# Building a slot table on one Trainium2 core: one-hots with the pair innermost, codes multiplied on VectorE, and one shared group moved behind the experts

## The chip, the cores and the metric

The kernel runs on one core of a Trainium2 chip. The metric is the time of one execution in device microseconds (us). TensorE is called PE here, VectorE DVE, ScalarE ACT, GpSimd POOL and SyncE SP.

## What is computed

A decoder layer over 8192 tokens (128 sequences of 64, width 128): self-attention, cross-attention and a feed-forward part, each added to its input and normalised. The part that matters here is the last one, a mixture of eight experts of width 512, of which each token takes two, beside eight small shared experts that every token takes (together also 512 wide):

```
probs = jax.nn.softmax(logits, axis=-1)
top_v, top_i = jax.lax.top_k(probs, K)
gates = jnp.zeros((T, e), probs.dtype).at[jnp.arange(T)[:, None], top_i].set(top_v)
g = jax.nn.silu(jnp.einsum('td,edf->etf', flat, w1_e))
u = jnp.einsum('td,edf->etf', flat, w3_e)
out_e = jnp.einsum('etf,efd->etd', g * u, w2_e)
routed = jnp.einsum('te,etd->td', gates, out_e).reshape(b, s, d)
...
shared = jnp.einsum('nbsf,nfd->bsd', gs * us, w2_s) / w1_s.shape[0]
return alpha * shared + (1.0 - alpha) * routed
```

## The kernel before

Five programs, one per engine, are written out by hand; what stands earlier in an engine's program runs earlier, and semaphores join the engines. The work has four stages.

Attention (lines 264 to 988) goes through 16 groups of 512 tokens and leaves the rows and columns of the third input in memory, and each token's two best experts in `top_i`.

Routing (lines 998 to 1405) does two things at once. The first is the shared experts for the first `EARLY` = 10 groups, in chunks: a group has four chunks (`FC`), and chunk n on PE is six products into two banks (`up`, lines 1149 to 1154), then eight instructions of `down` for the group before (line 1163). ACT takes the first bank through a Silu (line 1228), DVE multiplies it by the second into `s_hT` (line 1368), and once per group adds the shared result to the rows (`add_shared`, line 1334). ACT and POOL split a group's columns into a high and a low part (`x_high`, line 1208, and `x_low`, line 1118). The second thing is the slot table, laid between the chunks: for each of the 16384 pairs of a token and one of its experts DVE works out a slot (`place_of`, chunks 4 to 9; 128 columns of 128 pairs each), and the table that turns slots into tokens is a sum of products of two one-hots. From chunk `C0` = 10 on, one table chunk of `OC` = 6 pair columns goes with each shared chunk: DVE writes `oh_row` (line 1303, 128 wide per pair) and `oh_blk` (line 1307, 142 wide), ACT multiplies each pair's `oh_blk` by its code into `oh_code` (line 1216), and PE adds six products of `oh_row` and `oh_code` into bank 6 (`table_of`, line 1174), behind the next chunk. The pair is the outermost index of a one-hot, so an operand of a product lies in one piece:

```
nc.vector.tensor_tensor(oh_row[i % 3][:, 0:len(at), :], across(iota_row[:, :], len(at)),
                        over(row[:, at.start:at.stop], P), ALU.is_equal)
```

From chunk `LOOK` = 32 on, DVE reads the table back (`look_back`, lines 1312 to 1327), works out which expert owns a block (`owners`) and the gates (`shares`), and with ACT splits the eight experts' weights into high and low parts, one per chunk (`split`, lines 1235 and 1375). In the last four chunks the first two expert blocks are prepared as well (`ahead`).

Experts (lines 1408 to 1704) runs 71 blocks of 256 slots. POOL gathers two tiles of rows for a block (line 1470) and scatters two tiles of results (line 1478). The first 12 gathers go out in the last chunks of routing, once `src_tab` is there.

Combine (lines 1707 to 1965) sums the two experts' rows of each token, adds and normalises, group by group, mostly on DVE (`second`, line 1887, begins a group). The shared experts of the six remaining groups run beside it, two chunks per group of sums, four chunks ahead; their columns are loaded again by SP (line 1748).

The constants `iota_row` and `iota_blk`, against which the one-hots compare, are written by POOL at the very start (line 469).

Of the kernel before, what the change touches and what calls it, by code (L numbers as in the profile page):

```python
# [20 lines left out]
BF16 = mybir.dt.bfloat16  # L21
# [125 lines left out]
def decoder(nc, x, xT, ctx, ctxT, wqT, bq, wkT, bk, wvT, bv, gwT_in, w1_e, w3_e, w2_e, w1_s, w3_s, w2_s, out):  # L147
    stack = ExitStack()
    with stack:
        def sb(name, shape, dt=F32):  # L150
            return stack.enter_context(nc.sbuf_tensor(name, shape, dt))
# [40 lines left out]
        ones_f = sb("ones_f", [P, NT])  # L192
        iota_row = sb("iota_row", [P, P], BF16)
        iota_blk = sb("iota_blk", [P, NBT], BF16)
        first_slot = sb("first_slot", [P, NB])
# [68 lines left out]
def attention(nc, sem, bank, m):  # L264
# [13 lines left out]
    iota_e, before_m, ones_bf, ones_f = m["iota_e"], m["before_m"], m["ones_bf"], m["ones_f"]  # L278
    iota_row, iota_blk, first_slot = m["iota_row"], m["iota_blk"], m["first_slot"]
    unused_row, pair_code = m["unused_row"], m["pair_code"]  # L280
# [167 lines left out]
    def gpsimd(pool, early):  # L448
# [29 lines left out]
        iota(iota_e[:, :], [[1, E]], 0, 0)  # L478
        iota(iota_row[:, :], [[1, P]], 0, 0)
        iota(iota_blk[:, :], [[1, NBT]], 0, 0)  # L480
        iota(first_slot[:, :], [[BR, NB]], 0, 0)
# [508 lines left out]

N_CONSTS, ALL_CONSTS = 14, 24
CODE_0 = 70 * P
EARLY = 10
PRE = 3
# [3 lines left out]
def routing(nc, sem, bank, m):  # L998
# [5 lines left out]
    iota_e, before_m, ones_bf, ones_f = m["iota_e"], m["before_m"], m["ones_bf"], m["ones_f"]  # L1004
    iota_row, iota_blk, first_slot = m["iota_row"], m["iota_blk"], m["first_slot"]
    unused_row, pair_code = m["unused_row"], m["pair_code"]
# [11 lines left out]
    NK = NT * K  # L1018
    OC, C0 = 6, PRE + 7
    NC = -(-NK // OC)  # L1020
    LOOK = C0 + NC
# [9 lines left out]
    slot_r = sb("slot_r", [P, NK], I32)  # L1031
    oh_row = [sb(f"oh_row{n}", [P, OC, P], BF16) for n in range(3)]
    oh_blk = [sb(f"oh_blk{n}", [P, OC, NBT], BF16) for n in range(2)]
    oh_code = [sb(f"oh_code{n}", [P, OC, NBT], BF16) for n in range(2)]
    e8 = sb("e8", [P, NT, 8])
# [19 lines left out]
    x_ld = [sem(f"r_x_ld{n}") for n in range(2)]  # L1055
    all_ld = [sem(f"r_all_ld{n}") for n in range(EARLY // 2)]
    late_ld = sem("r_late_ld")
# [6 lines left out]
    ranks_ps = sem("r_ranks_ps")  # L1064
    oh_ok = sem("r_oh_ok")
    code_ok = sem("r_code_ok")
# [48 lines left out]
    def gpsimd(pool):  # L1115
# [10 lines left out]

        def rest():
            x_low(2)
            x_low(3)
            pool.wait_ge(attended.top_ok, NG)  # L1130
            nc.gpsimd.tensor_tensor(e8[:, :, :], top_v[:, :, :], over(top_v[:, :, 0], 8),
                                    ALU.subtract).then_inc(exp_in, 1)
            for g in range(4, LATER):
                x_low(g)
            for par in range(2):
                pool.wait_ge(attended.stored[par], 32 * (NG // 2))
            pool.wait_ge(src_ok, 1)
# [3 lines left out]
    def tensor(pe, ahead):  # L1141
# [28 lines left out]
        def table_of(i):  # L1170

            pe.wait_ge(code_ok, i + 1)
            for q in range(len(pairs(i))):
                last = nc.tensor.matmul(bank[6][:, 0:NBT], oh_row[i % 3][:, q, :], oh_code[i % 2][:, q, :],
                                        start=i == 0 and q == 0, stop=True, skip_group_check=True)
            last.then_inc(oh_used, 1)
# [28 lines left out]
    def scalar(act, ahead):  # L1205
# [3 lines left out]

        def codes(i):  # L1210

            act.wait_ge(oh_ok, i + 1)
            if i >= 2:
                act.wait_ge(oh_used, i - 1)
            for q, n in enumerate(pairs(i)):
                last = nc.scalar.activation(oh_code[i % 2][:, q, :], oh_blk[i % 2][:, q, :], ACT.Copy,  # L1216
                                            scale=code[:, n:n + 1])
            last.then_inc(code_ok, 1)

        def chunk(n):  # L1220
# [30 lines left out]
    def vector(dve, ahead):  # L1251
# [11 lines left out]
        def place_of(n):  # L1263
# [23 lines left out]
            if n == 5:  # L1287
# [6 lines left out]
                c_.add(nc.vector.tensor_copy(blk[:, :], slot_b[:, :]))  # L1294
                c_.add(nc.vector.tensor_copy(row[:, :], slot_r[:, :]))
                c_.wait()

        def one_hots(i):

            at = pairs(i)  # L1300
            if i >= 3:
                dve.wait_ge(oh_used, i - 2)
            nc.vector.tensor_tensor(oh_row[i % 3][:, 0:len(at), :], across(iota_row[:, :], len(at)),
                                    over(row[:, at.start:at.stop], P), ALU.is_equal)
            if i >= 2:
# [689 lines left out]
```

## Time and profile before

| | us |
|---|---|
| median of three runs (lowest, highest) | 726.52 (725.89, 728.41) |
| the profiled execution, its span | 727.54, 725.8 |
| PE busy | 665.5 (92% of the span) |
| ACT busy | 483.9 (67%) |
| POOL busy | 449.7 (62%) |
| DVE busy | 442.3 (61%) |

The mean granted clock of PE is 0.974 of full speed. A share of busy time is a mean over four stages with different limits, so the prediction reads it stage by stage: attention until about 178 us, routing until 292.4 us, the experts until 638.4 us, the last sums until the end. A row of a timeline gives start, duration, engine, line, operation, written and read tiles and their shapes, and in brackets the idle time ahead of it with what ended it. Instructions overlap a little, so what one costs in a row of others is the distance of two starts.

### The profile page before, as it was taken

The page shows a single profiled execution, that of the slowest core. Times are in us where ns is not written, and L with a number is a line of the kernel's source. Part 1 is how long each engine was busy: PE and PEld are TensorE (multiplying, and loading weights), DVE is VectorE, ACT ScalarE, POOL GpSimd, SP SyncE. Part 2 cuts the span into 40 slices and gives each one's busy share as a digit, 9 for nine tenths or more (in the row PEclk, how much of TensorE's full clock was granted, in tenths as well). Part 3 has the DMA queues.
Part 4 walks back from the last instruction along what each step waited for, and adds up shares of the span by engine and source line. Part 5 has one row for each costly group of instructions (what it writes and reads, how often), then busy time and mean ns, then how long its engine had stood idle before and what let it go on. Part 6 is the DMA issues. An engine that isn't in the chain of part 4 may idle for free.

```text
span 725.8 us, 16555 instructions
## 1 busy us (share of the span) xinstructions
PE 665.5 (92%) x5112; PEld 620.1 (85%) x5113; DVE 442.3 (61%) x1366; ACT 483.9 (67%) x1442; POOL 449.7 (62%) x471
## 2 busy tenths in 40 slices
PE   4899999987989998999999999999999999999840
PEld 2578888876779887999999999999999999988740
DVE  2589999986899989533333333333333333449895
ACT  4899999983268887555655565565556455546885
POOL 2388888897010116677777777777777777732322
PEclk9899999999999999999999999999999999999985
DMA  7457655563211246754555555555545555355573
GB/s 213 136 181 230 201 170 173 173 212 122 88 30 59 70 121 212 248 166 146 162 168 159 148 167 166 147 159 166 161 148 163 168 150 155 110 146 142 165 213 87
DMA packets 98194, 112.55 MB, mean 155 GB/s; under 512 B 11283, under 2 KB 73627, under 8 KB 98139
## 3 DMA queue, kind: packets, MB, share of 16 engines
q1 hardware_dynamic: 88752, 93.28, 42.3%
q0 software_dynamic: 9088, 18.63, 9.0%
q8 instruction: 22, 0.36, 0.2%
q14 instruction: 34, 0.27, 0.1%
q10 hardware_dynamic: 298, 0.01, 0.0%
HBM read 85.80 MB, written 26.08 MB: 154 GB/s over the span
## 4 chain that ended last, share of the span: by engine, by line
PE 67%; DVE 11%; ACT 7%; issue 6%; POOL 5%; DMA 3%; DVEq 0%; SPq 0%; POOLq 0%; ACTq 0%
PE bank L1576 16%; PE bank L1538 9%; PE bank L1539 9%; PE bank L1540 9%; PE bank L555 4%; POOL y_rows L1478 3%; PE bank L550 3%; PE bank L1163 3%; ACT ev L716 2%; PE bank L1530 2%; PE bank L580 2%; PE bank L1152 2%; DVE xg L1887 2%; PE bank L1153 2%; PE bank L1154 2%
## 5 line engine op out<-in xcount | busy, mean ns | idle before, releaser
L1670 DVE TENSOR_TENSOR s_hT<-s_sg,bank 128x512 f32<-128x512 f32 x142 | 97.7, 688 | 218.7 <-PE bank L1540 180.8
L1538 PE MATMUL bank<-e_x_hi,e_w_hi 128*128 128x256 f32 x568 | 172.1, 303 | 0.0
L1470 POOL DMA_INDIRECT xg<-x_rows,src_tab x142 | 139.1, 979 | 48.2 <-issue 35.6
L1478 POOL DMA_INDIRECT y_rows<-e_y,dst_tab x142 | 139.9, 985 | 43.3 <-issue 40.8
L1540 PE MATMUL bank<-e_x_hi,e_w_lo 128*128 128x256 f32 x568 | 160.6, 283 | 0.0
L1539 PE MATMUL bank<-e_x_lo,e_w_hi 128*128 128x256 f32 x568 | 160.5, 283 | 0.0
L1576 PE MATMUL bank<-w,s_hT 128*128 x1136 | 138.2, 275 | 0.0
L1576 PEld LDWEIGHTS bank<-w,s_hT 128*128 128x128 f32 x1136 | 133.1, 192 | 0.0
L1618 ACT ACTIVATE e_y<-bank 128x256 f32<-128x256 f32 x71 | 27.3, 384 | 123.1 <-PE bank L1576 94.0
L1539 PEld LDWEIGHTS bank<-e_x_lo,e_w_hi 128*128 128x128 f32 x568 | 109.0, 192 | 0.0
L1538 PEld LDWEIGHTS bank<-e_x_hi,e_w_hi 128*128 128x128 f32 x568 | 108.6, 191 | 0.0
L1540 PEld LDWEIGHTS bank<-e_x_hi,e_w_lo 128*128 128x128 f32 x568 | 108.5, 191 | 0.0
L1612 ACT ACTIVATE s_sg<-bank 128x512 f32<-128x512 f32 x142 | 84.8, 597 | 31.3 <-PE bank L1540 25.5
L1602 ACT ACTIVATE e_w_hi<-w_all 128x1024 fp32r x71 | 74.8, 1054 | 1.9 <-DVE w_at L1347 1.3
L1118 POOL TENSOR_TENSOR s_x_lo<-s_x2T,s_x_hi 128x512 fp32r<-128x512 f32 x10 | 13.9, 1393 | 78.2 <-ACT s_x_hi L1208 78.2
L1216 ACT ACTIVATE oh_code<-oh_blk,code 128x142 bf16<-128x142 bf16 x128 | 41.3, 401 | 9.1 <-DVE oh_blk L1307 9.0
L1163 PEld LDWEIGHTS bank<-w,s_hT 128*128 128x128 f32 x320 | 42.3, 195 | 4.8 <-DVE s_hT L1368 1.5
L1954 POOL TENSOR_TENSOR f_rs<-f_ve,minus_half 128x4 f32<-128x4 f32 x16 | 16.3, 1021 | 46.9 <-DVE f_ve L1915 46.9
L1163 PE MATMUL bank<-w,s_hT 128*128 128x128 f32 x320 | 42.9, 279 | 1.1 <-DVE s_hT L1368 1.1
L716 ACT ACTIVATE ev<-bank,kvbias 128x64 f32<-128x64 f32 x128 | 38.2, 327 | 5.0 <-DVE kvbias L834 4.9
L716 ACT ACTIVATE ek<-bank,kvbias 128x64 f32<-128x64 f32 x128 | 38.9, 385 | 0.0
L501 POOL TENSOR_TENSOR rs<-ve,minus_half 128x4 f32<-128x4 f32 x32 | 32.2, 1007 | 8.5 <-DVE ve L881 8.3
(172 smaller groups left out, 1472.1 us busy)
## 6 DMA issues: line engine op xcount, KB each, us to landing
e_w_lo<-w_lo_rows SPq DMA_DIRECT2D x68, 512.0 KB
yk<-y_rows SPq DMA_DIRECT2D x16, 512.0 KB, 4.2
xT_in<-in_xT_dram SPq DMA_DIRECT2D x16, 256.0 KB, 3.1
x_res<-in_x_dram SPq DMA_DIRECT2D x16, 256.0 KB, 3.4
w_all<-in_L_ffn_w_e_dram SPq DMA_DIRECT2D x16, 256.0 KB, 3.9
c_in<-in_ctx_dram SPq DMA_DIRECT2D x16, 256.0 KB, 2.9
cT_in<-in_ctxT_dram SPq DMA_DIRECT2D x16, 256.0 KB, 3.1
x_rows<-x SPq DMA_DIRECT2D x16, 256.0 KB, 2.4
```

The costliest lines, as they stand in the source:

```text
L716: last = nc.scalar.activation(e[:, b, :], batches(2 + n)[:, b, :], ACT.Exp, bias=kvbias[:, n, b:b + 1], accum_out=sums[gp][:, col:col + 1])
L1163: last = nc.tensor.matmul(bank[4 + par][:, t * D:(t + 1) * D], hT[par][c][:, t * P:(t + 1) * P], w2[:, SHARED, c * D:(c + 1) * D], start=( ...
L1216: last = nc.scalar.activation(oh_code[i % 2][:, q, :], oh_blk[i % 2][:, q, :], ACT.Copy, scale=code[:, n:n + 1])
L1470: nc.gpsimd.indirect_dma_start(xg[b % XR][:, t, :], None, x2_rows, bass.IndirectOffsetOnAxis(src_tab[:, i:i + 1], 0)).then_inc(gathered[b ...
L1478: nc.gpsimd.indirect_dma_start(y_rows, bass.IndirectOffsetOnAxis(dst_tab[:, n:n + 1], 0), y[b % R][:, t, :], None).then_inc(scattered[b % ...
L1538: nc.tensor.matmul(at, w_hi[r % WR][:, w], x_hi[r % R][:, :], start=True, stop=False)
L1539: nc.tensor.matmul(at, w_hi[r % WR][:, w], x_lo[r % R][:, :], start=False, stop=False)
L1540: last = nc.tensor.matmul(at, w_lo[r % WR][:, w], x_hi[r % R][:, :], start=False, stop=True)
L1576: last = nc.tensor.matmul(bank[4 + other][:, t * D:(t + 1) * D], hT[other][:, c, t * P:(t + 1) * P], w2[:, :, :].rearrange("p e f -> p (e ...
L1602: nc.scalar.activation(w_hi[b % WR][:, :], columns(w_all, at), ACT.Copy).then_inc(w_hi_ok, 1)
L1612: nc.scalar.activation(sg[half][:, :], bank[half][:, :], ACT.Silu).then_inc(sg_ok, 1)
L1670: nc.vector.tensor_tensor(hT[par][:, half * HC:(half + 1) * HC, :].rearrange("p c n -> p (c n)"), sg[half][:, :], bank[2 + half][:, :], AL ...
```

## The change

One-hots keep their values, but the pair becomes the innermost index: `oh_row` is 128 x 8 and `oh_code` 142 x 8 per partition, eight pairs to a table chunk (`OC` = 8), so that 16 table chunks take the place of 22, and `LOOK` becomes 26. The constants they compare with become as large as a one-hot; POOL writes them in routing, after the last routing choice, because routing's memory is attention's until then. DVE multiplies by the codes itself, in place and in bf16, and ACT's `codes` is gone. A product now reads its operands with a step of eight elements. `EARLY` goes from 10 to 9: nine shared groups (36 chunks) precede the experts and seven follow. The last chunk of table work, the splits and the preparation of the first blocks move with these numbers; 16 gathers go ahead of the experts instead of 12, and one `x_low` stands among them. In chunk 32 DVE waits for its own earlier work.

```diff
-EARLY = 10
+EARLY = 9
...
-    OC, C0 = 6, PRE + 7
-    NC = -(-NK // OC)
+    OC, C0 = 8, PRE + 7
+    NC = NK // OC
...
-    oh_row = [sb(f"oh_row{n}", [P, OC, P], BF16) for n in range(3)]
-    oh_blk = [sb(f"oh_blk{n}", [P, OC, NBT], BF16) for n in range(2)]
-    oh_code = [sb(f"oh_code{n}", [P, OC, NBT], BF16) for n in range(2)]
+    oh_row = [sb(f"oh_row{n}", [P, P, OC], BF16) for n in range(3)]
+    oh_code = [sb(f"oh_code{n}", [P, NBT, OC], BF16) for n in range(3)]
+    iota_row = sb("iota_row", [P, P, OC], BF16)
+    iota_blk = sb("iota_blk", [P, NBT, OC], BF16)
+    code_b = sb("code_b", [P, NK], BF16)
...
         def rest():
+            pool.wait_ge(attended.top_ok, NG)
+            for to, n in ((iota_row, P), (iota_blk, NBT)):
+                nc.gpsimd.iota(to[:, :, :], [[1, n], [0, OC]], base=0, channel_multiplier=0,
+                               allow_small_or_imprecise_dtypes=True).then_inc(iotas_ok, 1)
             x_low(2)
             x_low(3)
-            pool.wait_ge(attended.top_ok, NG)
...
-                last = nc.tensor.matmul(bank[6][:, 0:NBT], oh_row[i % 3][:, q, :], oh_code[i % 2][:, q, :],
+                last = nc.tensor.matmul(bank[6][:, 0:NBT], oh_row[i % 3][:, :, q], oh_code[i % 3][:, :, q],
...
-            for q, n in enumerate(pairs(i)):
-                last = nc.scalar.activation(oh_code[i % 2][:, q, :], oh_blk[i % 2][:, q, :], ACT.Copy,
-                                            scale=code[:, n:n + 1])
-            last.then_inc(code_ok, 1)
...
+                c_.add(nc.vector.tensor_copy(code_b[:, :], code[:, :]))
...
-            nc.vector.tensor_tensor(oh_row[i % 3][:, 0:len(at), :], across(iota_row[:, :], len(at)),
-                                    over(row[:, at.start:at.stop], P), ALU.is_equal)
-            if i >= 2:
-                dve.wait_ge(code_ok, i - 1)
-            nc.vector.tensor_tensor(oh_blk[i % 2][:, 0:len(at), :], across(iota_blk[:, :], len(at)),
-                                    over(blk[:, at.start:at.stop], NBT), ALU.is_equal).then_inc(oh_ok, 1)
+            nc.vector.tensor_tensor(oh_code[i % 3][:, :, :], iota_blk[:, :, :],
+                                    across(blk[:, at.start:at.stop], NBT), ALU.is_equal).then_inc(blk_ok, 1)
+            nc.vector.tensor_tensor(oh_row[i % 3][:, :, :], iota_row[:, :, :],
+                                    across(row[:, at.start:at.stop], P), ALU.is_equal)
+            dve.wait_ge(blk_ok, i + 1)
+            nc.vector.tensor_tensor(oh_code[i % 3][:, :, :], oh_code[i % 3][:, :, :],
+                                    across(code_b[:, at.start:at.stop], NBT), ALU.mult).then_inc(code_ok, 1)
...
+                if n == EARLY * FC - 4:
+                    c_.wait()
```

On DVE, where the slots are done and the first table chunk begins (`blk`, `row` and `code_b` are the slots' parts and codes, `x_all` the rows to which the shared result is added), before:

```order
L1294 CAST blk<-slot_b 128x128
L1295 CAST row<-slot_r 128x128
L1334 SCALAR_TENSOR_TENSOR x_all<-bank,x_all 128x512
L1303 TENSOR_TENSOR oh_row<-iota_row,row 128x768
L1307 TENSOR_TENSOR oh_blk<-iota_blk,blk 128x852
L1368 TENSOR_TENSOR s_hT<-s_sg,bank 128x512
```

and in the change:

```order
L1285 CAST blk<-slot_b 128x128
L1286 CAST row<-slot_r 128x128
L1287 CAST code_b<-code 128x128
L1329 SCALAR_TENSOR_TENSOR x_all<-bank,x_all 128x512
L1297 TENSOR_TENSOR oh_code<-iota_blk,blk 128x1136
L1299 TENSOR_TENSOR oh_row<-iota_row,row 128x1024
L1302 TENSOR_TENSOR oh_code<-oh_code,code_b 128x1136
L1363 TENSOR_TENSOR s_hT<-s_sg,bank 128x512
```

Two instructions ahead of a chunk's `s_hT` became three, for eight pairs instead of six.

On PE, the end of a chunk with its table products in the middle of routing (`w` holds the shared experts' weights), before:

```order
L1152 MATMUL bank<-s_x_hi,w_hi 128x512
L1153 MATMUL bank<-s_x_lo,w_hi 128x512
L1154 MATMUL bank<-s_x_hi,w_lo 128x512
L1163 MATMUL bank<-w,s_hT 128x128 x4
L1174 MATMUL bank<-oh_code,oh_row 128x142 x6
```

and in the change:

```order
L1155 MATMUL bank<-s_x_hi,w_hi 128x512
L1156 MATMUL bank<-s_x_lo,w_hi 128x512
L1157 MATMUL bank<-s_x_hi,w_lo 128x512
L1166 MATMUL bank<-w,s_hT 128x128 x4
L1177 MATMUL bank<-oh_code,oh_row 128x142 x8
```

The place is the same, with eight products in it.

On DVE, the last chunks ahead of the experts (`split_lo` is a weight split, `e_w_lo` and `e_x_lo` belong to the first expert blocks), before:

```order
L1659 TENSOR_TENSOR e_w_lo<-w_all,e_w_hi 128x1024
L1368 TENSOR_TENSOR s_hT<-s_sg,bank 128x512
L1375 TENSOR_TENSOR split_lo<-w_all,split_hi 128x1024
L1664 TENSOR_TENSOR e_x_lo<-bank,e_x_hi 128x256
L1368 TENSOR_TENSOR s_hT<-s_sg,bank 128x512
L1375 TENSOR_TENSOR split_lo<-w_all,split_hi 128x1024
L1664 TENSOR_TENSOR e_x_lo<-bank,e_x_hi 128x256
```

and in the change:

```order
L1370 TENSOR_TENSOR split_lo<-w_all,split_hi 128x1024
L1653 TENSOR_LOAD w_at
L1656 ISA
L1656 TENSOR_TENSOR e_w_lo<-w_all,e_w_hi 128x1024
L1363 TENSOR_TENSOR s_hT<-s_sg,bank 128x512
L1661 TENSOR_TENSOR e_x_lo<-bank,e_x_hi 128x256
L1363 TENSOR_TENSOR s_hT<-s_sg,bank 128x512
L1661 TENSOR_TENSOR e_x_lo<-bank,e_x_hi 128x256
```

The last two splits, which stood between and behind the last two `s_hT`, stand ahead of both.

## Rows read from the trace of the kernel before

**Rows 1.** Busy time by stretch: stretch, length, PE, PEld, DVE, ACT, POOL, clock, DMA.

```profile
210.00:220.00 10.00, 10.00 (x63) 8.96 (x62) 8.97 (x11) 8.26 (x25) 1.28 (x1) 0.83 0.17 52
220.00:268.00 48.00, 47.95 (x354) 42.71 (x353) 45.27 (x56) 43.52 (x123) 5.18 (x4) 1.00 0.32 83
268.00:292.40 24.40, 21.41 (x136) 17.99 (x135) 23.11 (x43) 16.84 (x22) 14.64 (x13) 1.00 0.51 179
```

**Rows 2.** Timeline of PE: a chunk without a table, then one with it.

```profile
192.07 0.48 PE L1152 MATMUL bank<-s_x_hi,w_hi 128*128 128x512 f32 x1
...
194.37 0.48 PE L1152 MATMUL bank<-s_x_hi,w_hi 128*128 128x512 f32 x1
...
221.21 0.54 PE L1174 MATMUL bank<-oh_code,oh_row 128*128 128x142 bf16 x6
221.56 0.48 PE L1152 MATMUL bank<-s_x_hi,w_hi 128*128 128x512 f32 x1
...
224.28 0.48 PE L1152 MATMUL bank<-s_x_hi,w_hi 128*128 128x512 f32 x1
```

**Rows 3.** Timeline of PE: the first two tables.

```profile
208.72 0.55 PE L1174 MATMUL bank<-oh_code,oh_row 128*128 128x142 bf16 x6 [2.68 <-ACT oh_code L1216]
...
212.61 0.92 PE L1174 MATMUL bank<-oh_code,oh_row 128*128 128x142 bf16 x6
213.27 0.61 PE L1152 MATMUL bank<-s_x_hi,w_hi 128*128 128x512 f32 x1
```

**Rows 4.** Timeline of DVE: the first one-hots, and one that collides with POOL.

```profile
204.80 0.95 DVE L1303 TENSOR_TENSOR oh_row<-iota_row,row 128x768 bf16<-128x768 bf16 x1
205.67 1.04 DVE L1307 TENSOR_TENSOR oh_blk<-iota_blk,blk 128x852 bf16<-128x852 bf16 x1
...
238.41 1.47 DVE L1303 TENSOR_TENSOR oh_row<-iota_row,row 128x768 bf16<-128x768 bf16 x1
```

**Rows 5.** Timeline of DVE: 142 elements with one source and with two.

```profile
268.75 0.24 DVE L1316 CAST pick<-pick 128x142 f32<-128x142 int32 x1
...
272.40 0.30 DVE L1325 TENSOR_TENSOR dst_tab<-pick 128x142 uint32<-128x142 f32 x1
```

**Rows 6.** Timeline of DVE: the count, read with eight float32 from element to element.

```profile
189.59 0.69 DVE L1267 TENSOR_REDUCE cnt<-bank 128x8 f32<-128x512 f32 x1
```

**Rows 7.** Timeline of POOL: a constant at the start, and the idle time in routing.

```profile
4.40 0.26 POOL L469 IOTA iota_blk<- 128x142 bf16 x1
...
191.96 1.30 POOL L1118 TENSOR_TENSOR s_x_lo<-s_x2T,s_x_hi 128x512 fp32r<-128x512 f32 x1 [10.18 <-ACT s_x_hi L1208]
```

**Rows 8.** Timelines of DVE and PE: look-back, a split, and the first expert product.

```profile
268.13 0.30 DVE L1314 COPY pick<-bank 128x142 f32<-128x142 f32 x1 [0.27 <-PE bank L1174]
...
270.07 1.22 DVE L1375 TENSOR_TENSOR split_lo<-w_all,split_hi 128x1024 fp32r<-128x1024 f32 x1
271.20 0.68 DVE L1368 TENSOR_TENSOR s_hT<-s_sg,bank 128x512 f32<-128x512 f32 x1
271.80 0.68 DVE L1334 SCALAR_TENSOR_TENSOR x_all<-bank,x_all 128x512 f32<-128x512 f32 x1
...
292.42 0.36 PE L1538 MATMUL bank<-e_x_hi,e_w_hi 128*128 128x256 f32 x1
```

**Rows 9.** Timelines of ACT and POOL: the last expert result, and its last scatter.

```profile
638.74 0.39 ACT L1618 ACTIVATE e_y<-bank 128x256 f32<-128x256 f32 x1 [1.40 <-PE bank L1576]
...
641.92 0.96 POOL L1478 DMA_INDIRECT y_rows<-e_y,dst_tab  x1 [0.30 <-issue]
```

**Rows 10.** Timeline of DVE: starts of groups of the last sums.

```profile
673.04 1.89 DVE L1887 SCALAR_TENSOR_TENSOR xg<-yk,gates,xg 128x128 f32<-128x128 f32 x4 [0.48 <-ACT xg L1840]
...
684.41 1.14 DVE L1887 SCALAR_TENSOR_TENSOR xg<-yk,gates,xg 128x128 f32<-128x128 f32 x4 [0.48 <-ACT xg L1840]
...
693.41 1.14 DVE L1887 SCALAR_TENSOR_TENSOR xg<-yk,gates,xg 128x128 f32<-128x128 f32 x4
...
713.10 1.13 DVE L1887 SCALAR_TENSOR_TENSOR xg<-yk,gates,xg 128x128 f32<-128x128 f32 x4
```

More of the change, by code:

```diff
@@ L192, in decoder @@
         ones_f = sb("ones_f", [P, NT])
-        iota_row = sb("iota_row", [P, P], BF16)
-        iota_blk = sb("iota_blk", [P, NBT], BF16)
         first_slot = sb("first_slot", [P, NB])
@@ L278, in attention @@
     iota_e, before_m, ones_bf, ones_f = m["iota_e"], m["before_m"], m["ones_bf"], m["ones_f"]
-    iota_row, iota_blk, first_slot = m["iota_row"], m["iota_blk"], m["first_slot"]
+    first_slot = m["first_slot"]
     unused_row, pair_code = m["unused_row"], m["pair_code"]
@@ L478, in gpsimd @@
         iota(iota_e[:, :], [[1, E]], 0, 0)
-        iota(iota_row[:, :], [[1, P]], 0, 0)
-        iota(iota_blk[:, :], [[1, NBT]], 0, 0)
         iota(first_slot[:, :], [[BR, NB]], 0, 0)
@@ L988, in attention @@
                     done=Attended(stored=stored, l_ps=l_ps, top_ok=top_ok, all_ld=all_ld))
-N_CONSTS, ALL_CONSTS = 14, 24
+N_CONSTS, ALL_CONSTS = 14, 22
 CODE_0 = 70 * P
-EARLY = 10
+EARLY = 9
 PRE = 3
@@ L1004, in routing @@
     iota_e, before_m, ones_bf, ones_f = m["iota_e"], m["before_m"], m["ones_bf"], m["ones_f"]
-    iota_row, iota_blk, first_slot = m["iota_row"], m["iota_blk"], m["first_slot"]
+    first_slot = m["first_slot"]
     unused_row, pair_code = m["unused_row"], m["pair_code"]
@@ L1018, in routing @@
     NK = NT * K
-    OC, C0 = 6, PRE + 7
-    NC = -(-NK // OC)
+    OC, C0 = 8, PRE + 7
+    NC = NK // OC
+    assert NC * OC == NK
     LOOK = C0 + NC
@@ L1055, in routing @@
     x_ld = [sem(f"r_x_ld{n}") for n in range(2)]
-    all_ld = [sem(f"r_all_ld{n}") for n in range(EARLY // 2)]
+    all_ld = [sem(f"r_all_ld{n}") for n in range(-(-EARLY // 2))]
     late_ld = sem("r_late_ld")
@@ L1064, in routing @@
     ranks_ps = sem("r_ranks_ps")
-    oh_ok = sem("r_oh_ok")
+    iotas_ok = sem("r_iotas_ok")
+    blk_ok = sem("r_blk_ok")
     code_ok = sem("r_code_ok")
@@ L1208, in x_high @@
             nc.scalar.activation(x_hi[g % 2][:, :], x2T[g % 2][:, :], ACT.Copy).then_inc(x_hi_ok, 1)
-        def codes(i):
-            act.wait_ge(oh_ok, i + 1)
-            if i >= 2:
-                act.wait_ge(oh_used, i - 1)
-            for q, n in enumerate(pairs(i)):
-                last = nc.scalar.activation(oh_code[i % 2][:, q, :], oh_blk[i % 2][:, q, :], ACT.Copy,
-                                            scale=code[:, n:n + 1])
-            last.then_inc(code_ok, 1)
         def chunk(n):
@@ L1241, in rest @@
                     split(n - LOOK)
-                if 0 <= n - C0 < NC:
-                    codes(n - C0)
                 if n == LOOK + 1:
@@ L1300, in one_hots @@
             at = pairs(i)
+            if i == 0:
+                dve.wait_ge(iotas_ok, 2)
             if i >= 3:
                 dve.wait_ge(oh_used, i - 2)
-            nc.vector.tensor_tensor(oh_row[i % 3][:, 0:len(at), :], across(iota_row[:, :], len(at)),
-                                    over(row[:, at.start:at.stop], P), ALU.is_equal)
-            if i >= 2:
-                dve.wait_ge(code_ok, i - 1)
-            nc.vector.tensor_tensor(oh_blk[i % 2][:, 0:len(at), :], across(iota_blk[:, :], len(at)),
-                                    over(blk[:, at.start:at.stop], NBT), ALU.is_equal).then_inc(oh_ok, 1)
+            nc.vector.tensor_tensor(oh_code[i % 3][:, :, :], iota_blk[:, :, :],
[5 more added lines that the diff above has]
+                                    across(code_b[:, at.start:at.stop], NBT), ALU.mult).then_inc(code_ok, 1)
         def look_back(n):
@@ L1329, in add_shared @@
         def add_shared(g, par):
-            dve.wait_ge(all_ld[g // 2], 16 * 2)
+            dve.wait_ge(all_ld[g // 2], 16 * min(2, EARLY - g // 2 * 2))
             dve.wait_ge(y_ps, g + 1)
```

## The prediction

> **What bounds the kernel now.** I read the stretches first [rows 1]. From 220 to 268 us PE is busy 47.95 of 48.00 us and DVE 45.27: the table stretch is filled on both, with ACT at 43.52. From 268 to 292.4 it is DVE that is full (23.11 of 24.40 us) and PE waits. In the experts PE never stops, so that stretch only moves as a block. Then I read one chunk. On PE a chunk without a table takes 194.37 - 192.07 = 2.30 us and one with a table of six pairs 224.28 - 221.56 = 2.72 us, of which the six table products take 221.56 - 221.21 = 0.35 us, or 0.058 us a pair; so 2.37 us lie beside the table [rows 2]. On DVE a one-hot of 768 elements takes 0.87 us from its start to the next one's, or 1.07 ns an element by the two rows (0.08 to 0.09 us more for 84 elements) and about 0.05 us fixed [rows 4]. Every fourth one-hot takes 1.47 us in place of 0.95 us: it runs into POOL's `x_lo`.
>
> The profiled execution took 727.54 us (span 725.8 us), 1.0 us above the median of 726.52 us. The differences below are taken inside its span and applied to the median.
>
> **The start of the table.** PE waits 2.68 us for ACT's first codes and starts at 208.72 us; the granted clock of 210 to 220 us is then 0.83, so partly at the lower level, and the first table-to-table distance is 212.61 - 208.72 = 3.89 us in place of 2.72 us [rows 1, 3]. In the change DVE makes the codes itself. It adds one cast (0.24 us, as for 142 elements [rows 5]) and three bf16 instructions of 1136, 1024 and 1136 elements. Their price is not in the trace. One element per 1.07 ns gives 1.27 + 1.14 + 1.27 = 3.7 us; two at a time gives 0.66 + 0.60 + 0.66 = 1.92 us. That DVE can take two at a time shows in 142 elements: 0.24 us with one source, 0.30 us with two [rows 5]. I take 1.92 us, because now all three operands have adjacent 2-byte elements innermost, and the old broadcast repeated one element. DVE starts its first one-hot at 204.80 us [rows 4]; with 0.24 + 1.92 us the codes are ready at about 206.95 us, 1.8 us before the old first table. A wait of 1.1 us is left; I take it that the clock stays up, and it costs 1.5 us if not.
> The Trainium skill (VectorE: DVE Perf Modes, The perf-mode tier table) has bf16 `tensor_tensor` out of SBUF at two elements a cycle. No run here shows it yet; by it the sum is the one taken, without it the third rival's.
>
> **The table itself.** ACT loses 128 code instructions, which stood beside PE and are worth nothing by themselves once PE is the bound. Tables go from 22 to 16, with 128 products as before. DVE per chunk: 1.92 + 0.60 for `hT` [rows 8] + a quarter of `add_shared` (0.15) + a quarter of the collision (0.52/4 = 0.13) = 2.80 us. PE per chunk: 2.37 us + eight pairs. The price of a pair is the open term. Both operands of a product now step 16 bytes from one element to the next, and no PE operand in the trace does that. Lower bound: 0.058 us, as now. Upper bound: the strided read that the trace has, DVE's count over `bank` with 32 bytes between elements, takes 0.69 us for 512, no more than a contiguous one [rows 6, 8], so a strided element comes at least every 1.07 ns, and 142 take 0.152 us. I take 0.117 us, half the present rate, two thirds of the way: the new operand resembles the strided row in what changes, and six products at the lower clock, at 0.66/6 = 0.110 us each [rows 3], are the nearest measured case of half the rate. A chunk is then 2.37 + 0.94 = 3.31 us and DVE is hidden under it. From the first table to look-back: 15 x 3.31 + 0.94 + 0.2 until DVE sees it = 50.8 us, so look-back starts at 257.75 us in place of 268.13 us [rows 8]: **-10.4 us**. At 0.058 us it is 250.2 us (-17.9 us), at 0.152 us 262.2 us (-5.9 us).
> The Trainium skill (Advanced Engine Details and Errata, SBUF Cachelines) says that SBUF is read in lines of 16 bytes, that two hits on a line are needed to hide its latency, and that a new line for each access costs speed. That rule speaks against this change; the old table read eight elements of a line, and no row of before can test it. By it the first rival falls and the sum is the forecast's or worse.
>
> **The late chunks.** From look-back to the first expert product 24.3 us pass (268.13 to 292.42), and DVE is the bound [rows 1, 8]. All its work remains: look-back, owners, shares, eight splits. Ten chunks lie there in place of eight, so two more `hT` (0.60 us each) precede the experts, and the last split (1.13 us), which ran behind the last `hT`, now runs ahead of it: at most 2.3 us more, at least 1.2 us. I take **+2.0 us**. What is late next there is still DVE. The experts start at 292.42 - 10.4 + 2.0 = 284.0 us.
>
> **POOL and the moved constants.** The two iotas move from the start to just after the last routing choice, with eight times the elements; in proportion to `iota_blk` (0.26 us for 142) that is at most 3.9 us. POOL is idle 10.2 us in front of its next `x_lo` [rows 7], so they cost nothing; without that idle time they would delay `x_lo` one for one. Waiting for the last choice ahead of `x_lo` rather than behind it falls into the same idle time. Sixteen gathers instead of twelve go out before the experts, among them one `x_lo`. POOL issues one DMA per 1.28 us and ends with the last scatter at 641.92 us, while its data was ready at 638.74 + 0.39 us [rows 9]; without arrears two scatters would have it done by about 641.2 us. **-0.6 us** (0 to -0.7).
>
> **The seventh late group.** Its four chunks now lie among the last sums, where DVE sets the pace. Two groups with a shared pair take 11.37 us (673.04 to 684.41) when the next group's columns are still to be loaded, and 9.00 us (684.41 to 693.41) when not; without shared chunks six groups take 19.69 us, or 6.56 us for two [rows 10]. A seventh shared group turns one 9.00 into 11.37 and one 6.56 into 9.00: **+4.8 us**. If nothing waits for the load, +2.4 us. The added DVE wait at chunk 32 follows its own finished work and holds back only the next expert's `w_lo`: nothing.
>
> **Sum.** -10.4 + 2.0 - 0.6 + 4.8 = -4.2 us: **722.3 us**.
>
> **Rivals.**
> *Strided reads are free* (0.058 us a pair). For it: six products of 512 float32 columns and eight of 128 fit into 2.30 us [rows 2], so PE is fed twice the bytes a column that a bf16 operand has, and bytes are not short. Against: the stride is new to both operands. -17.9 + 2.0 - 0.6 + 4.8 = -11.7: 714.8 us.
> *The table products become the bound for good.* If both operands are slowed and take turns, a pair costs twice the half rate, 0.233 us; a chunk is 4.24 us, and look-back starts at 272.6 us: +4.5 + 2.0 - 0.6 + 4.8 = +10.7, 737.2 us. It decides from 0.15 us a pair on: there the 5.9 us won at the table equal the 6.2 us given back behind it.
> *DVE stays at one element a cycle.* 3.7 us of one-hots make a chunk of 4.54 us on DVE; the first table waits until 208.7 us and look-back until 277.5 us: +9.4 + 2.0 + 4.2 = +15.6, 742.1 us. Against it stands [rows 5].
> *The win is eaten without a new bound*: the same table at 0.15 us a pair, or a clock that falls at the shorter wait too: within 0.3%, about 726.5 us.
>
> **Chances.** Forecast (0.08 to 0.145 us a pair) 0.50; free reads 0.26; products as the bound 0.12; slow one-hots 0.07; eaten 0.05. A measurement of this kernel tells 0.3%, 2.2 us, from no change. Faster: free reads and 0.42 of the forecast's 0.50, so 0.68. Same: the rest of it and the eaten case, 0.13. Slower: the products as the bound and the slow one-hots, 0.19. The range takes in the first rival with 2 us to spare and the upper bound of the pair, 726.8 us, with the 0.7 us of POOL's term: 712.5 to 727.5 us; it leaves out the two slow cases.
>
> **What would show it.** In the timeline of PE the distance of two table starts: 3.3 us (2.84 if reads are free, 4.2 if the products bound). The pair price: the eight products' start to the next up product's, 0.94 us. DVE's three one-hot instructions: 0.6 to 0.7 us each, or 1.2. The first table's wait: near 1.1 us, released by DVE. The first expert product near 284 us. The sums from the last scatter to the end: 4 to 5 us longer than the old 84 us. If the table distance is right and the total is not, the late group or the late chunks were mis-sized.

## The result and the profile after

The changed kernel takes **744.02 us** (median of 9 runs, 742.13 to 750.01) against 727.40 us for the kernel before in the same comparison (10 runs). The ratio is **1.0227, with a 95% interval of 1.0195 to 1.0259**: 2.3% slower, where 722.3 us and faster had been forecast, and outside the range of 712.5 to 727.5 us. The profiled execution took 743.55 us with a span of 741.8 us, 16.0 us over the span of before.

The busy time by stretch of the kernel after (columns as in [rows 1]): first from 205 us to look-back, then from there to the first expert product.

```profile
205.00:275.49 70.49, 69.54 (x347) 52.20 (x347) 45.61 (x70) 11.98 (x20) 5.18 (x4) 0.98 0.23 61
275.49:303.58 28.09, 25.56 (x162) 21.78 (x161) 26.53 (x47) 17.73 (x24) 18.60 (x16) 1.00 0.55 192
```

In the table stretch DVE has become light (45.61 of 70.49 us; it was 45.27 of 48.00 in [rows 1]), as the change wanted. PE is full, and the stretch is longer: look-back starts at 275.49 us, not at 268.13 as in [rows 8] nor at the forecast's 257.75. Look-back on DVE and the first expert product on PE:

```profile
275.49 0.30 DVE L1309 COPY pick<-bank 128x142 f32<-128x142 f32 x1 [2.18 <-PE bank L1177]
...
303.58 0.36 PE L1535 MATMUL bank<-e_x_hi,e_w_hi 128*128 128x256 f32 x1
```

PE's timeline, the rows that answer to [rows 2, 3]: the first tables, two later ones, and a chunk without a table.

```profile
206.83 2.25 PE L1177 MATMUL bank<-oh_code,oh_row 128*128 128x142 bf16 x8 [0.95 <-DVE oh_code L1302]
...
212.56 2.25 PE L1177 MATMUL bank<-oh_code,oh_row 128*128 128x142 bf16 x8
...
216.92 2.21 PE L1177 MATMUL bank<-oh_code,oh_row 128*128 128x142 bf16 x8
218.75 0.62 PE L1155 MATMUL bank<-s_x_hi,w_hi 128*128 128x512 f32 x1
...
221.26 2.22 PE L1177 MATMUL bank<-oh_code,oh_row 128*128 128x142 bf16 x8
...
277.47 0.48 PE L1155 MATMUL bank<-s_x_hi,w_hi 128*128 128x512 f32 x1
...
279.75 0.48 PE L1155 MATMUL bank<-s_x_hi,w_hi 128*128 128x512 f32 x1
```

The step from one table to the next is 221.26 - 216.92 = 4.34 us. Eight products take 218.75 - 216.92 = 1.83 us until the next up product starts, **0.229 us a pair**; it was 0.058. From here on "the price of a pair" is always this distance over eight. A chunk without a table still takes 2.28 us.

DVE's timeline, the rows that answer to [rows 4]: the three new instructions, and one that meets POOL's `x_lo`.

```profile
204.77 0.74 DVE L1297 TENSOR_TENSOR oh_code<-iota_blk,blk 128x1136 bf16<-128x1136 bf16 x1
205.42 0.68 DVE L1299 TENSOR_TENSOR oh_row<-iota_row,row 128x1024 bf16<-128x1024 bf16 x1
206.02 0.74 DVE L1302 TENSOR_TENSOR oh_code<-oh_code,code_b 128x1136 bf16<-128x1136 bf16 x1
206.69 0.68 DVE L1363 TENSOR_TENSOR s_hT<-s_sg,bank 128x512 f32<-128x512 f32 x1
...
217.50 1.13 DVE L1297 TENSOR_TENSOR oh_code<-iota_blk,blk 128x1136 bf16<-128x1136 bf16 x1
```

From 204.77 to 206.69 us they take 1.92 us, the forecast's number. The rule of the Trainium skill that the prediction named (VectorE: DVE Perf Modes, The perf-mode tier table) agrees with the trace here: 0.65 us from one start to the next for 1136 elements is 0.57 ns an element, about half of the 1.07 ns of [rows 4].

Behind the table: the last expert result on ACT, the last scatter on POOL, and the first and last group of the sums on DVE, which answer to [rows 9, 10].

```profile
649.91 0.38 ACT L1615 ACTIVATE e_y<-bank 128x256 f32<-128x256 f32 x1 [1.40 <-PE bank L1573]
```

```profile
652.60 0.96 POOL L1475 DMA_INDIRECT y_rows<-e_y,dst_tab  x1 [0.31 <-issue]
```

```profile
660.43 1.14 DVE L1884 SCALAR_TENSOR_TENSOR xg<-yk,gates,xg 128x128 f32<-128x128 f32 x4 [2.84 <-ACT xg L1837]
...
729.01 1.13 DVE L1884 SCALAR_TENSOR_TENSOR xg<-yk,gates,xg 128x128 f32<-128x128 f32 x4
```

The same points in both kernels account for all of the 16.0 us (spans 725.8 and 741.8 us):

| stretch | before, us | after, us | difference | forecast |
|---|---|---|---|---|
| start to look-back | 268.13 | 275.49 | +7.36 | -10.4 |
| look-back to first expert product | 24.29 | 28.09 | +3.80 | +2.0 |
| first expert product to last result | 346.32 | 346.33 | +0.01 | 0 |
| last result to last scatter | 3.18 | 2.69 | -0.49 | -0.6 |
| last scatter to first group of the sums | 7.85 | 7.83 | -0.02 | 0 |
| first to last group of the sums | 63.33 | 68.58 | +5.25 | +4.8 |
| last group to the end | 12.70 | 12.79 | +0.09 | 0 |

The forecast was 4.2 us less, the trace has 16.0 us more; of the 20.2 us between them 17.8 lie in the first line.

### The profile page after: what moved, and what is told of

Read it like the earlier page. It is cut to its first block, busy times and chain, and to the rows that moved or that the text cites. A ratio compares the mean times of both kernels' runs of the same rounds, so it can differ in the third digit from the quotient of the medians.

```text
span 741.8 us, 16411 instructions
## 1 busy us (share of the span) xinstructions
PE 686.8 (93%) x5112; PEld 630.9 (85%) x5113; DVE 434.0 (58%) x1371; ACT 446.4 (60%) x1314; POOL 454.7 (61%) x471
## 4 chain that ended last, share of the span: by engine, by line
PE 71%; DVE 11%; ACT 7%; issue 4%; DMA 3%; POOL 2%; DVEq 0%; ACTq 0%; SPq 0%; POOLq 0%
PE bank L1573 17%; PE bank L1535 9%; PE bank L1536 9%; PE bank L1537 9%; PE bank L1177 4%; PE bank L551 4%; PE bank L1166 3%; PE bank L546 3%; PE bank L1527 2%; ACT ev L712 2%; PE bank L1155 2%; DVE xg L1884 2%; PE bank L1157 2%; PE bank L1156 2%; PE bank L576 1%
## 5 line engine op out<-in xcount | busy, mean ns | idle before, releaser
L1667 DVE TENSOR_TENSOR s_hT<-s_sg,bank 128x512 f32<-128x512 f32 x142 | 97.7, 688 | 219.4 <-PE bank L1537 217.2
L1467 POOL DMA_INDIRECT xg<-x_rows,src_tab x142 | 142.5, 1004 | 53.7 <-issue 36.1
L1573 PEld LDWEIGHTS bank<-w,s_hT 128*128 128x128 f32 x1136 | 133.1, 192 | 0.0
L1609 ACT ACTIVATE s_sg<-bank 128x512 f32<-128x512 f32 x142 | 84.8, 597 | 38.1 <-PE bank L1537 30.9
L1221 ACT ACTIVATE s_sg<-bank 128x512 f32<-128x512 f32 x36 | 21.4, 596 | 76.5 <-PE bank L1157 75.5
L1118 POOL TENSOR_TENSOR s_x_lo<-s_x2T,s_x_hi 128x512 fp32r<-128x512 f32 x9 | 11.6, 1287 | 71.0 <-ACT s_x_hi L1211 71.0
L1166 PEld LDWEIGHTS bank<-w,s_hT 128*128 128x128 f32 x288 | 38.1, 195 | 2.9
L1363 DVE TENSOR_TENSOR s_hT<-s_sg,bank 128x512 f32<-128x512 f32 x36 | 24.4, 684 | 24.2 <-PE bank L1157 18.4
L1166 PE MATMUL bank<-w,s_hT 128*128 128x128 f32 x288 | 38.3, 279 | 0.0
```

Of the source, the lines that this page charges most:

```text
L1166: last = nc.tensor.matmul(bank[4 + par][:, t * D:(t + 1) * D], hT[par][c][:, t * P:(t + 1) * P], w2[:, SHARED, c * D:(c + 1) * D], start=( ...
L1467: nc.gpsimd.indirect_dma_start(xg[b % XR][:, t, :], None, x2_rows, bass.IndirectOffsetOnAxis(src_tab[:, i:i + 1], 0)).then_inc(gathered[b ...
L1573: last = nc.tensor.matmul(bank[4 + other][:, t * D:(t + 1) * D], hT[other][:, c, t * P:(t + 1) * P], w2[:, :, :].rearrange("p e f -> p (e ...
L1609: nc.scalar.activation(sg[half][:, :], bank[half][:, :], ACT.Silu).then_inc(sg_ok, 1)
L1667: nc.vector.tensor_tensor(hT[par][:, half * HC:(half + 1) * HC, :].rearrange("p c n -> p (c n)"), sg[half][:, :], bank[2 + half][:, :], AL ...
```

## Experiments

All eight start from the changed kernel. The first question is which operand of a table product pays for the step of 16 bytes. The theory that the prediction's second rival had priced was that both are slowed and take turns; against it stood one operand alone, or a cause outside PE.

**The weights alone strided.** The moving operand is made contiguous, by one small instruction a pair.

```
-    oh_code = [sb(f"oh_code{n}", [P, NBT, OC], BF16) for n in range(3)]
+    oh_code = [sb(f"oh_code{n}", [P, OC, NBT], BF16) for n in range(3)]
...
-                last = nc.tensor.matmul(bank[6][:, 0:NBT], oh_row[i % 3][:, :, q], oh_code[i % 3][:, :, q],
+                last = nc.tensor.matmul(bank[6][:, 0:NBT], oh_row[i % 3][:, :, q], oh_code[i % 3][:, q, :],
...
+            for q, n in enumerate(at):
+                last = nc.vector.tensor_scalar(oh_code[i % 3][:, q, :], iota_blk[:, 0, :], blk[:, n:n + 1],
+                                               code[:, n:n + 1], ALU.is_equal, ALU.mult)
```

> Only the weights of a table product (the rows' one-hots) keep the step of 16 bytes; the moving operand (block one-hots times codes) lies contiguous, made by eight two-operation instructions a chunk, one a pair, with the pair's block and code as per-partition scalars. In the changed kernel a pair took 0.229 us (1.83 us for eight). If both operands are slowed and take turns (the rival that priced 0.233), a pair is near 0.107 + 0.01 = 0.11 to 0.17 us, and the time falls by 128 x 0.06 to 0.12 = 8 to 15 us, to 729 to 736 us. If only the moving operand is slowed (142 columns at a quarter of 2.4 a ns would be 0.237 us), a pair is 0.06 to 0.07 us and the time 722 to 724 us. If only the weights are, it stays at 0.23 us and 744 us. DVE per chunk: 0.60 + 8 x 0.15 (142 float32 elements step 0.15 us in look-back) + 0.6 = 2.4 us, under PE.

Measured: 730.64 us, ratio to the kernel before 1.0023 (0.9989 to 1.0056). PE's timeline of this kernel:

```profile
230.19 0.74 PE L1177 MATMUL bank<-oh_code,oh_row 128*128 128x142 bf16 x8
230.73 0.48 PE L1155 MATMUL bank<-s_x_hi,w_hi 128*128 128x512 f32 x1
...
233.80 0.73 PE L1177 MATMUL bank<-oh_code,oh_row 128*128 128x142 bf16 x8 [0.55 <-DVE oh_code L1300]
```

A pair is (230.73 - 230.19) / 8 = 0.068 us, which only the theory of the moving operand had expected. By its time alone the run would have fitted "both take turns" (729 to 736 us), and the moving operand's 722 to 724 us were missed. The rows show another reason for that: the bracket has PE waiting for DVE, whose small instructions cost more than assumed (their price is read in the run with both operands contiguous).

**The moving operand alone strided.** The mirror image: `oh_row` contiguous by eight small instructions, `oh_code` as in the changed kernel.

```
-                last = nc.tensor.matmul(bank[6][:, 0:NBT], oh_row[i % 3][:, :, q], oh_code[i % 3][:, :, q],
+                last = nc.tensor.matmul(bank[6][:, 0:NBT], oh_row[i % 3][:, q, :], oh_code[i % 3][:, :, q],
...
+            for q, n in enumerate(at):
+                nc.vector.tensor_scalar(oh_row[i % 3][:, q, :], iota_row[:, 0, :], row[:, n:n + 1], None,
+                                        ALU.is_equal)
```

> The other half: the weights lie contiguous (eight one-operation instructions a chunk with a scalar a pair), and only the moving operand keeps the step of 16 bytes. Both slowed and taking turns: 0.118 us a pair for 142 columns at half rate, up to 0.17, so 730 to 736 us. Only the moving operand slowed: 0.23 us and 744 us. Only the weights slowed: 0.06 us and 722 to 724 us. DVE per chunk about 2.66 + 0.6 us, under PE unless a pair is below 0.1 us.

Measured: 744.48 us, ratio 1.0198 (1.0131 to 1.0266). PE's timeline:

```profile
232.47 2.18 PE L1177 MATMUL bank<-oh_code,oh_row 128*128 128x142 bf16 x8
234.26 0.62 PE L1155 MATMUL bank<-s_x_hi,w_hi 128*128 128x512 f32 x1
```

A pair is 0.224 us, against 0.229 with both operands strided: nearly the whole price is back with the moving operand alone. The two runs together refute "both take turns" and show the moving operand as the cause. The profile's groups of weight loads, of the changed kernel and of the one with everything contiguous (below), say what the weights do:

```profile
L1177 PEld LDWEIGHTS bank<-oh_code,oh_row 128*128 128x128 bf16 x128 | 18.0, 145 | 11.7 <-DVE oh_code L1302 1.1
```

```profile
L1177 PEld LDWEIGHTS bank<-oh_code,oh_row 128*128 128x128 bf16 x128 | 8.1, 99 | 20.1 <-DVE oh_code L1301 20.1
```

A strided load does take longer, 145 against 99 ns, but nearly all of it lies beside the products: the pair is 0.068 us with strided weights and 0.061 us with everything contiguous. The Trainium skill (SBUF — State Buffer, Who interferes with whom) gives PE two independent read ports, one for the moving operand and one for the weights; the trace agrees, as a load 46 ns longer lengthens a pair by 7 ns only.

**Both contiguous.**

> Both operands contiguous, all else as in the changed kernel (eight pairs a chunk, nine groups ahead, no codes on ACT). Every theory that puts the loss on the step of 16 bytes expects 0.058 us a pair, as before the change: a chunk of 2.30 + 8 x 0.07 = 2.86 us on PE, look-back near 250 us in place of 275.5, and with the late chunks and the late group as the changed kernel shows them (+3.8, -0.5, +5.3 us against before) 742 - 25 = about 717 to 719 us. Sixteen small DVE instructions a chunk at 0.15 us are 2.4 us, with hT and a quarter of the sum 3.2 us: if they really cost that, DVE sets the chunk and the time is about 724 us. If the loss came from eight pairs a chunk or from the DVE one-hots and not from the step, it stays above 735 us.

Measured: 740.58 us, ratio 1.0167 (1.0088 to 1.0247). Both expected times were missed, 717 to 719 us with PE as the bound and about 724 us with DVE, and the time alone would have spoken against the step as the cause (above 735 us). The rows speak otherwise: a pair costs 0.061 us on PE, and PE waits for DVE. First PE, then DVE of this kernel:

```profile
233.55 0.68 PE L1177 MATMUL bank<-oh_code,oh_row 128*128 128x142 bf16 x8 [1.71 <-DVE oh_code L1301]
234.04 0.48 PE L1155 MATMUL bank<-s_x_hi,w_hi 128*128 128x512 f32 x1
```

```profile
234.01 1.38 DVE L1298 TENSOR_SCALAR oh_row<-iota_row,row 128x128 bf16<-128x128 bf16 x8
235.31 1.91 DVE L1301 TENSOR_SCALAR oh_code<-iota_blk,blk,code 128x142 bf16<-128x142 bf16 x8
237.13 0.68 DVE L1363 TENSOR_TENSOR s_hT<-s_sg,bank 128x512 f32<-128x512 f32 x1
```

Sixteen small instructions take 237.13 - 234.01 = 3.12 us where three large ones took 1.92: (237.13 - 235.31) / 8 = 0.23 us for one with two scalars, where 0.15 had been taken from a form with constants. Some chunks are longer, and from table to table it is 4.11 us on average ((270.25 - 208.61) / 15, from the first and the last table's start). With DVE as the bound the kernel is about as slow as with PE as the bound. So a contiguous layout is right for PE, but not by this way of making it.

**Four pairs innermost.** Both operands in two halves, each `[P, n, 4]`, so that they step 8 bytes.

```
-    oh_code = [sb(f"oh_code{n}", [P, NBT, OC], BF16) for n in range(3)]
...
+    OW = 4
...
+    oh_code = [sb(f"oh_code{n}", [P, OC // OW, NBT, OW], BF16) for n in range(3)]
...
-                last = nc.tensor.matmul(bank[6][:, 0:NBT], oh_row[i % 3][:, :, q], oh_code[i % 3][:, :, q],
+                last = nc.tensor.matmul(bank[6][:, 0:NBT], oh_row[i % 3][:, q // OW, :, q % OW],
+                                        oh_code[i % 3][:, q // OW, :, q % OW],
```

> Four pairs innermost instead of eight, in two halves a chunk: both operands step 8 bytes, so two elements share 16 bytes; DVE does the same elements in twice as many instructions (six of about 0.35 us). If a pair's price goes by lines of 16 bytes of which two hits are enough, it returns to 0.06 to 0.08 us, a chunk to 2.9 us and the time to 718 to 724 us. If it goes by any step at all, or by a step over 4 bytes, a pair stays at 0.23 us and the time at 744 us. If it goes in proportion to the step, about 0.12 us a pair and 730 us.

Measured: 727.18 us, ratio 0.9982 (0.9949 to 1.0014). PE's timeline:

```profile
230.39 1.20 PE L1178 MATMUL bank<-oh_code,oh_row 128*128 128x142 bf16 x8
231.32 0.50 PE L1156 MATMUL bank<-s_x_hi,w_hi 128*128 128x512 f32 x1
```

0.116 us a pair, half the price at half the step, as "in proportion" had it. Here both operands step 8 bytes; the price is put down to the moving one because strided weights alone added 0.007 us. Two elements of one 16-byte line do not bring the price back.

**A step of 32 bytes.** The moving operand's rows padded from 8 to 16 elements.

```
-    oh_code = [sb(f"oh_code{n}", [P, NBT, OC], BF16) for n in range(3)]
+    OW = 16
+    oh_code = [sb(f"oh_code{n}", [P, NBT, OW], BF16) for n in range(3)]
```

> The changed kernel with the moving operand's rows padded from 8 to 16 elements, so that its columns step 32 bytes; the same elements, weights unchanged. If a column's price goes on in proportion to its step, a pair is 0.47 us and the time about 744 + 128 x 0.237 = 774 us. If it is a price for each new piece of SBUF that a column touches, it is the same as at 16 bytes: 0.23 us a pair and 744 us.

Measured: 743.77 us (one run, so the rows have to carry the reading). PE's timeline:

```profile
233.84 2.25 PE L1178 MATMUL bank<-oh_code,oh_row 128*128 128x142 bf16 x8
235.71 0.62 PE L1156 MATMUL bank<-s_x_hi,w_hi 128*128 128x512 f32 x1
```

0.234 us a pair against 0.229: past 16 bytes the price hardly grows any more. The Trainium skill (Advanced Engine Details and Errata, SBUF Cachelines) has lines of 16 bytes with a penalty where each access takes a new line, and full speed from two hits a line on. The first half agrees with the trace (16 and 32 bytes cost nearly the same, 0.229 and 0.234 us); the second does not hold for this operand, since at 8 bytes there are two hits a line and a pair still costs 0.116 us. The measurement decides.

**Two pairs innermost, moving operand only.** If the price goes on falling in proportion to the step (0.229 us at 16 bytes, 0.116 at 8), a step of 4 bytes costs no more than a contiguous operand, and three large DVE instructions still make the chunk. The weights keep their step of 16 bytes.

```
-    oh_code = [sb(f"oh_code{n}", [P, NBT, OC], BF16) for n in range(3)]
+    OW = 2
+    oh_code = [sb(f"oh_code{n}", [P, OC // OW, NBT, OW], BF16) for n in range(3)]
...
-                last = nc.tensor.matmul(bank[6][:, 0:NBT], oh_row[i % 3][:, :, q], oh_code[i % 3][:, :, q],
+                last = nc.tensor.matmul(bank[6][:, 0:NBT], oh_row[i % 3][:, :, q], oh_code[i % 3][:, q // OW, :, q % OW],
...
+            def halves(ap):
+                return ap[:, at.start:at.stop].rearrange("p (g w) -> p g w", w=OW).unsqueeze(2).broadcast_to(
+                    [P, OC // OW, NBT, OW])
```

> Only the moving operand is laid out anew: pairs of two innermost, so that its columns step 4 bytes, still made by one instruction for eight pairs; the weights keep their 16 bytes. By a price that goes in proportion to the moving operand's step down to 4 bytes (0.229 us at 16, 0.116 us at 8), a pair is back at 0.06 to 0.07 us, a chunk at 2.30 + 8 x 0.08 = 2.9 us, look-back near 207 + 15 x 2.9 + 0.7 = 251.5 us in place of 275.5, and the time near 744 - 24 = 720 us: faster than before the change. If any step costs a quarter or half, it stays at 731 us or more. If DVE falls to one element a cycle with two elements innermost (1.2 us for 1136), a chunk is 3.9 us on DVE, look-back near 266 us and the time 734 us.

Measured: **718.77 us, ratio 0.9874 (0.9853 to 0.9895)**: 1.3% faster than before the change. PE's timeline, then DVE's:

```profile
232.53 0.73 PE L1178 MATMUL bank<-oh_code,oh_row 128*128 128x142 bf16 x8
233.05 0.48 PE L1156 MATMUL bank<-s_x_hi,w_hi 128*128 128x512 f32 x1
...
235.42 0.71 PE L1178 MATMUL bank<-oh_code,oh_row 128*128 128x142 bf16 x8
```

```profile
233.31 0.74 DVE L1302 TENSOR_TENSOR oh_code<-iota_blk,blk 128x1136 bf16<-128x1136 bf16 x1
233.97 0.68 DVE L1305 TENSOR_TENSOR oh_row<-iota_row,row 128x1024 bf16<-128x1024 bf16 x1
234.58 0.74 DVE L1308 TENSOR_TENSOR oh_code<-oh_code,code_b 128x1136 bf16<-128x1136 bf16 x1
235.24 0.68 DVE L1369 TENSOR_TENSOR s_hT<-s_sg,bank 128x512 f32<-128x512 f32 x1
...
250.64 0.30 DVE L1315 COPY pick<-bank 128x142 f32<-128x142 f32 x1 [0.70 <-PE bank L1178]
```

A pair is 0.065 us, a chunk 235.42 - 232.53 = 2.89 us, and DVE pays nothing for the shorter run: 1.93 us for the three instructions. Look-back starts at 250.64 us. That one layout is worth 744.02 - 718.77 = 25 us, more than the whole loss, and it shows the moving operand's step as the cause of it.

**The group's move.** Ten groups ahead of the experts and six behind, first in the changed kernel, then with the layout just shown. The edit is `EARLY = 10` in both.

> The changed kernel with ten groups ahead of the experts again and six behind: the group's move alone undone. Its late group was read as +5.25 us between the first and the last group of the sums (68.58 us in place of 63.33), so that stretch returns to 63.3 us. Four more chunks lie ahead of the experts: 4 x 2.28 = 9.1 us if PE paces them, 4 x 0.60 + 0.6 = 3.0 us if DVE does. So 744 - 5.25 + 3.0 to 9.1 = 742 to 748 us. If moving the group is what made the kernel slower, it is under 735 us.

> The 4-byte layout of the moving operand with ten groups ahead and six behind. Against the same layout with nine: -5.25 us behind the experts, +3.0 to +9.1 us ahead of them: 718 to 724 us if that one comes to 720. Which side it falls on says whether the group's move is worth having by itself.

Measured: 748.95 us, ratio 1.0294 (1.0266 to 1.0321), and 727.13 us, ratio 0.9982 (0.9966 to 0.9998). Both are slower than their twins with nine groups, by 4.9 and 8.4 us, and both lie past the upper end that had been expected (748 and 724). PE of the first, in the stretch ahead of the experts, and its first expert product; then DVE's first and last group of the sums:

```profile
300.82 0.50 PE L1155 MATMUL bank<-s_x_hi,w_hi 128*128 128x512 f32 x1 [1.62 <-POOL s_x_lo L1118]
...
313.97 0.36 PE L1535 MATMUL bank<-e_x_hi,e_w_hi 128*128 128x256 f32 x1
```

```profile
670.76 1.14 DVE L1884 SCALAR_TENSOR_TENSOR xg<-yk,gates,xg 128x128 f32<-128x128 f32 x4 [2.79 <-ACT xg L1837]
...
734.11 1.13 DVE L1884 SCALAR_TENSOR_TENSOR xg<-yk,gates,xg 128x128 f32<-128x128 f32 x4
```

The sums take 734.11 - 670.76 = 63.35 us again, as before the change: the 5.25 us belong to the group's move. Ahead of the experts, look-back to first product grows from 28.09 to 39.33 us (274.64 to 313.97), 11.2 us for four chunks. Four chunks of PE at 2.28 us are 9.1 us of it; 1.62 us is a new wait, as the last `x_lo` now stands between the gathers on POOL.

The second of the two shows what the table's new form is worth if no group moves: 727.13 against 727.97 us for the kernel before, next to nothing, although look-back starts 14.8 us earlier (253.29 us). Its experts start at 293.62 us in place of 292.42. DVE and PE of its profiled execution (728.87 us), then the busy time and granted clock (columns as in [rows 1]):

```profile
253.29 0.31 DVE L1315 COPY pick<-bank 128x142 f32<-128x142 f32 x1 [0.70 <-PE bank L1178]
...
264.95 1.23 DVE L1376 TENSOR_TENSOR split_lo<-w_all,split_hi 128x1024 fp32r<-128x1024 f32 x1 [3.40 <-DMA w_lo_rows<-split_lo]
```

```profile
266.83 0.80 PE L1156 MATMUL bank<-s_x_hi,w_hi 128*128 128x512 f32 x1 [3.67 <-DVE s_hT L1369]
...
293.62 0.36 PE L1541 MATMUL bank<-e_x_hi,e_w_hi 128*128 128x256 f32 x1
```

```profile
265.00:270.00 5.00, 3.17 (x12) 2.90 (x13) 4.89 (x9) 1.91 (x3) 4.31 (x3) 0.62 0.47 170
270.00:275.00 5.00, 5.00 (x21) 4.20 (x21) 4.97 (x9) 2.75 (x4) 4.09 (x4) 0.69 0.67 243
```

Two things hold the experts back here, and no run takes them apart. With ten groups ahead of the experts PE has the same forty chunks to do as before the change, four more than its twin with nine (9.1 us). And there is a wait that the profile of the twin does not have: DVE stands 3.40 us until a DMA has stored an earlier split, PE waits 3.67 us for DVE behind it, and PE's clock is then partly at the lower level (0.62 and 0.69). So it is shown that against the kernel before this table gives 0.8 us with ten groups ahead of the experts, and 9.2 us with nine, the group's move included. That the earlier look-back pays only because four chunks leave PE's full stretch is likely and not shown; nor was the group moved in the kernel before, which would say what the move is worth by itself there.

## Why the prediction was wrong

**The step that failed** is the price of a pair. The prediction took 0.117 us, "two thirds of the way" between 0.058 and 0.152 us; it is 0.229 us. The upper bound was no bound: it came from a strided read of float32 by DVE, one element per 1.07 ns, and PE takes a column of the moving operand at a step of 16 bytes only every 1.6 ns (0.229 / 142). That the row belonged to another engine, another type and another memory (a bank, into which PE writes its sums, not the SBUF, where the one-hots lie) was the weakness, and the range then rested on it. With the measured price look-back misses its forecast by 17.74 us, which the rows account for: the first table -0.12 us (206.83 against 206.95), the first step between tables 5.73 in place of 3.31 us (+2.42), fourteen further ones of 4.334 us ((273.23 - 212.56) / 14) in place of 3.31 (+14.33), and the last table until look-back 2.26 in place of 1.14 us (+1.12). Of the 1.02 us that a step is longer, 0.90 are the eight products; the rest is the up product behind them, which takes 0.62 in place of 0.48 us and was not in the sum either.

**The second rival**, products as the bound at 0.233 us a pair and 737.2 us, had the price and the place; it was given 0.12. Its mechanism was wrong: not two slowed operands in turn, but the moving one alone, as the first two experiments show. That twice the assumed half rate is so near to the measured price is luck. It came out 6.8 us low against the median. Of the 16.0 us by which the span grew it has 10.7; the other 5.3 are +2.9 at the table (7.36 in place of 4.5), +1.8 in the late chunks, +0.6 behind the experts (5.25 - 4.8, 0.1 of POOL's term, 0.1 at the end).

**The clock at the first table.** The prediction took it that the shorter wait leaves the clock up, at 1.5 us if not. PE waited 0.95 us, the granted clock of 210 to 215 us was 0.70, partly at the lower level, and the first step was 1.4 us longer than the later ones. With the same wait of 0.95 us it was 0.77 there in the changed kernel with ten groups, but stayed at 1.00 in the runs with the two-pair layout and in the padded one. What decides it stays open; it is worth 1.4 us.

**DVE and the third rival.** DVE's price held (1.92 us) and the rival fell; that its 742.1 us lies nearest to the measured time is chance. The ground for the price was thin: [rows 5] are two instructions on 4-byte elements that differ by 0.06 us, and show nothing of bf16 with two sources. The change did take the bound from DVE; PE's own instructions took it over.

**The late chunks**: +3.80 in place of +2.0 us. The prediction said that DVE is late next there and priced the two added chunks by their `hT`. PE is busy 25.56 of 28.09 us, 4.26 more than before (21.30 of 24.29), and only 0.46 us of that fell into its idle time. Priced by PE's 2.28 us, with at most its 3.0 us of idle time as cover, the two added chunks are 1.6 to 4.6 us, which holds the measured number. DVE's work in the stretch grew as well, by more than the price by `hT` had it: 26.53 us busy in place of 23.14, and PE still waits 2.5 us for `s_hT` there. Which of the two sets the stretch was not tested.

**POOL** came to -0.49 us (forecast -0.6), the iotas were hidden, and **the seventh late group** cost 5.25 us (forecast 4.8).

**A part that was not priced by itself** is what the group's move gives. The forecast's -10.4 us at look-back is not a gain of the table alone: with ten groups ahead of the experts 14.8 us at look-back came to 0.8 us in the time, as the last experiment shows, though not by which of its two causes.

## What to carry to other kernels

A layout serves the engine that writes it and the engine that reads it; when one-hots are turned so that VectorE can take two at a time, price the matmul's moving operand at the new step as well, and look for the smallest run (here two elements) that still serves the writer. A bound read from another engine's row is an estimate and no bound: where a term is open by a factor of four, the range has to reach to the case in which that term becomes the bound. And before an earlier start is counted as a gain, ask which work can leave the full stretch because of it.

## What was not expected of the hardware

- The price of a 142-column bf16 product by the step of its moving operand: 2 bytes 0.061 us, 4 bytes 0.065, 8 bytes 0.116, 16 bytes 0.229, 32 bytes 0.234 (at 4, 16 and 32 bytes with strided weights as well, which alone add 0.007). From 4 to 16 bytes it nearly doubles each time that the step does, and then it stays. All of these are bf16 operands, and the 8 bytes are those of both; why the price grows so and then stops is not shown.
- Weights with a step of 16 bytes take 145 in place of 99 ns to load, and nearly all of it is hidden beside the products.
- DVE's bf16 instruction keeps its rate with only two elements innermost: 1136 elements in 0.66 us.
- An instruction with two per-partition scalars on 142 elements takes 0.23 us from one to the next, where 0.15 us had been taken from one with constants.
